# Graph attention: leaky scores from two broadcast rows, and heads in two groups

### What does this kernel compute?

```python
for h in range(Ws.shape[0]):
    Wx = x @ Ws[h] + Wb[h]
    d = Wx.shape[-1]
    s = Wx[v_tgt] @ a_w[h, :d] + Wx[v_src] @ a_w[h, d:] + a_b[h]
    s = jax.nn.leaky_relu(s, negative_slope=0.2)
    alpha = _segment_softmax(s, v_tgt, n)
    outs.append(jax.ops.segment_sum(alpha[:, None] * Wx[v_src], v_tgt, num_segments=n))
...
x = _layernorm(x + _L1_gnn_ref(x, edge_index, L1_gnn_Ws, L1_gnn_Wb, L1_gnn_a_w, L1_gnn_a_b), axis=-1)
```

### What was edited?

Let s be the source's score and t the target's. Before, a tile was max(s + t, 0.2 (s + t)). The new kernel writes it as max(0.8 s, -0.8 t) + 0.2 s and leaves out the term t, which is constant in a row. The rows 0.8 s and 0.2 s are both broadcast, and one VectorE instruction makes a tile from them. As two rows of all heads would need twice the memory, the loop goes over four heads for all eight blocks and then over the other four, whose rows are loaded over the first ones. The columns -0.8 t come out of the row matmul, now with 32 weight columns instead of 8, and are turned over by eight transposes behind the first block of the feature matmul; the 32 column matmuls are gone. ScalarE no longer makes 0.2 (s + t), writes the exponential in place (z has 5 buffers, PSUM and turned tiles 3 each), copies every turned tile, and scales the heads by the reciprocals of the denominators that VectorE makes. GpSimd adds them to x behind its 40 scatters.

```diff
-    c.fold = c.early[:, at + 2 * HEADS:at + (2 + 2 * FB) * HEADS].rearrange("p (n f h) -> p n f h", n=2, f=FB)
+    c.fold = c.early[:, at + 2 * HEADS:at + (2 + 4 * FB) * HEADS].rearrange("p (f n h) -> p f n h", n=4, f=FB)
...
-            for n in (1, 0):
+            known(nc.vector.memset(c.fold[:, :, 3, :], 0.0))
+            for n, to in ((1, 1), (0, 2)):
                 known(nc.vector.tensor_tensor(
                     each, c.w_s, c.a_w[:, :, n * DH:n * DH + DH].unsqueeze(1).to_broadcast([P, FB, HEADS, DH]),
                     ALU.mult))
-                known(nc.vector.tensor_reduce(c.fold[:, n, :, :], each, AX, ALU.add))
+                known(nc.vector.tensor_reduce(c.fold[:, :, to, :], each, AX, ALU.add))
+            known(nc.vector.tensor_scalar(c.fold[:, :, 0, :], c.fold[:, :, 1, :], 0.8, None, ALU.mult))
+            known(nc.vector.tensor_scalar(c.fold[:, :, 1, :], c.fold[:, :, 1, :], 0.2, None, ALU.mult))
+            known(nc.vector.tensor_scalar(c.fold[:, :, 2, :], c.fold[:, :, 2, :], -0.8, None, ALU.mult))
...
     TILES = NB * HEADS
-    ZS, ES, PS = 4, 3, 2
-    ON_DVE = (2, 6)
+    ZS, TS, PS = 5, 3, 3
...
+
+    s_rows = c.nc.dram_tensor("s_rows", [2 * HEADS, N], F32, kind="Internal").ap()
...
-        s_all = sbo("s_all", [P, HEADS, N])
+        s_high = sbo("s_high", [P, GROUP, N])
+        s_low = sbo("s_low", [P, GROUP, N])
+
+        def load_scores(sp, h):
+            j = h % GROUP
+            for to, row in ((s_high, h), (s_low, HEADS + h)):
+                sp.dma_start(to[:, j, :], s_rows[row, :].partition_broadcast(P)).then_inc(s_arrived[j], 16)
+
...
+            row_ps = psum(c, "row_ps", [SCORES, 2, D], stack)
...
-                sp.dma_start(s_rows, s_row[:]).then_inc(s_stored, 16)
+                sp.dma_start(s_rows, s_row[0:2 * HEADS, :]).then_inc(s_stored, 16)
                 sp.wait_ge(s_stored, 16)
-                for h in range(HEADS):
-                    sp.dma_start(s_all[:, h, :], s_rows[h, :].partition_broadcast(P)).then_inc(s_arrived[h], 16)
+                for h in range(GROUP):
+                    load_scores(sp, h)
...
-                        last = nc.tensor.matmul(row_ps[:, half, :], c.fold[:, 1, f, :],
+                        last = nc.tensor.matmul(row_ps[:, half, :], c.fold[:, f, :, :],
                                                 x_t[:, f, half * D:half * D + D], start=(f == 0), stop=(f == FB - 1))
                 last.then_inc(rows_ready, 1)
                 for b in range(NB):
-                    for f in range(FB):
-                        last = nc.tensor.matmul(col_ps[:, b, :], x_t[:, f, b * P:b * P + P], c.fold[:, 0, f, :],
-                                                start=(f == 0), stop=(f == FB - 1))
-                last.then_inc(cols_ready, 1)
-                for b in range(NB):
+                    if b == 1:
+                        pe.wait_ge(rows_taken, 1)
+                        for k in range(NB):
+                            last = nc.tensor.transpose(col_ps[:, k, :], s_row[:, k * P:k * P + P],
+                                                       c.ident[0:SCORES, 0:SCORES])
+                        last.then_inc(cols_ready, 1)
...
-                dve.wait_ge(t_ready, 1)
-                nc.vector.tensor_scalar(t_low[:], t_j[:], 0.2, None, ALU.mult).then_inc(t_ready, 1)
...
-            sum_ps = [psum(c, f"sum_ps{b}", [P, 2, D], stack) for b in range(2)]
+            head = c.early[:, PS * N:PS * N + 2 * GROUP * DH].rearrange("p (s d) -> p s d", s=2)
+            turn_ps = [psum(c, f"turn_ps{b}", [P, NB, P], stack) for b in range(TS)]
+            sum_ps = [psum(c, f"sum_ps{b}", [P, GROUP, DH + 1], stack) for b in range(2)]
...
+            def place(n):
+                g, b, j = n // (NB * GROUP), n // GROUP % NB, n % GROUP
+                return b, g * GROUP + j, j
+
+            def own(u):
+                g, b = u // NB, u % NB
+                return c.x[:, b, g * GROUP * DH:(g + 1) * GROUP * DH]
 
             @block.gpsimd
             def _(pool):
                 scatter_records(c, SCATTERED, TE)
+                for u in range(UNITS - 1):
+                    pool.wait_ge(heads_out, u + 1)
+                    nc.gpsimd.tensor_tensor(own(u), own(u), head[:, u % 2, :], ALU.add).then_inc(heads_added, 1)
 
...
+                for h in range(GROUP, HEADS):
+                    sp.wait_ge(sloped, NB * GROUP - GROUP + h % GROUP + 1)
+                    load_scores(sp, h)
...
-                def slope(n):
-                    b, h = n // HEADS, n % HEADS
-                    if b == 0:
-                        act.wait_ge(s_arrived[h], 16)
-                    if n >= ZS:
-                        act.wait_ge(probs_ready, n - ZS + 1)
-                    nc.scalar.activation(z[:, n % ZS, :], s_all[:, h, :], ACT.Identity, bias=t_low[:, h, b:b + 1],
-                                         scale=0.2).then_inc(sloped, 1)
-
                 def exponential(n):
                     act.wait_ge(topped, n + 1)
-                    if n >= ES:
-                        act.wait_ge(probs_turned, n - ES + 1)
-                    nc.scalar.activation(prob[:, n % ES, :], z[:, n % ZS, :], ACT.Exp, bias=top[:, n:n + 1],
+                    nc.scalar.activation(z[:, n % ZS, :], z[:, n % ZS, :], ACT.Exp, bias=top[:, n:n + 1],
                                          scale=-1.0).then_inc(probs_ready, 1)
 
...
-                    nc.scalar.copy(prob_t[:, n % PS, :, :], turn_ps[n % 2][:]).then_inc(turned_by[n % HEADS in ON_DVE], 1)
-
-                slope(0)
-                slope(1)
+                    nc.scalar.copy(prob_t[:, n % PS, :, :], turn_ps[n % TS][:]).then_inc(probs_out, 1)
+
+                def scale_heads(u):
+
+                    act.wait_ge(dens_ready, u + 1)
+                    if u >= 2:
+                        act.wait_ge(heads_added, u - 1)
+                    for j in range(GROUP):
+                        last = nc.scalar.activation(head[:, u % 2, j * DH:j * DH + DH], sum_ps[u % 2][:, j, 0:DH],
+                                                    ACT.Copy, scale=den[:, u % 2, j:j + 1])
+                    last.then_inc(heads_out, 1)
+
                 for n in range(TILES):
-                    if n + 2 < TILES:
-                        slope(n + 2)
                     exponential(n)
-                    if n and (n - 1) % HEADS not in ON_DVE:
+                    if n:
                         take_turned(n - 1)
+                    if n > GROUP and n % GROUP == 3:
+                        scale_heads(n // GROUP - 1)
                 take_turned(TILES - 1)
+                scale_heads(UNITS - 1)
                 root(act)
...
-                    if n >= 2:
-                        pe.wait_ge(turned_by[(n - 2) % HEADS in ON_DVE], taken(n - 2))
+                    if n >= TS:
+                        pe.wait_ge(probs_out, n - TS + 1)
                     for k in range(NB):
-                        last = nc.tensor.transpose(turn_ps[n % 2][:, k, :], prob[:, n % ES, k * P:k * P + P],
-                                                   c.ident[:])
+                        last = nc.tensor.transpose(turn_ps[n % TS][:, k, :], z[:, n % ZS, k * P:k * P + P], c.ident[:])
                     last.then_inc(probs_turned, 1)
 
                 def add_up(n):
-                    b, h = n // HEADS, n % HEADS
-                    pe.wait_ge(turned_by[n % HEADS in ON_DVE], taken(n))
-                    if b >= 2 and h == 0:
-                        pe.wait_ge(heads_out, b - 1)
-                    at = (h % 4) * (DH + 1)
+                    u, (b, h, j) = n // GROUP, place(n)
+                    pe.wait_ge(probs_out, n + 1)
+                    if u >= 2 and j == 0:
+                        pe.wait_ge(heads_out, u - 1)
                     for k in range(NB):
-                        last = nc.tensor.matmul(sum_ps[b % 2][:, h // 4, at:at + DH + 1], prob_t[:, n % PS, k, :],
-                                                wx[:, k, h, :], start=(k == 0), stop=(k == NB - 1))
+                        last = nc.tensor.matmul(sum_ps[u % 2][:, j, :], prob_t[:, n % PS, k, :], wx[:, k, h, :],
+                                                start=(k == 0), stop=(k == NB - 1))
                     last.then_inc(sums_ready, 1)
...
+                def slope(n):
+
+                    b, h, j = place(n)
+                    if b == 0:
+                        dve.wait_ge(s_arrived[j], 32 * (h // GROUP + 1))
+                    if n >= ZS:
+                        dve.wait_ge(probs_turned, n - ZS + 1)
+                    nc.vector.scalar_tensor_tensor(z[:, n % ZS, :], s_high[:, j, :], t_j[:, h, b:b + 1], s_low[:, j, :],
+                                                   ALU.max, ALU.add).then_inc(sloped, 1)
+
                 def highest(n):
 
-                    b, h = n // HEADS, n % HEADS
                     dve.wait_ge(sloped, n + 1)
-                    if b == 0:
```

(93 more changed lines are left out.)

### Where does the old version spend its time?

The page is one execution under the profiler, slowest core; times in us unless marked ns, Lnnn a source line. Parts: engine busy times, 40 slices in busy tenths (PEclk is TensorE's granted clock), DMA queues, the critical chain, the costliest instruction groups (busy, mean ns, idle before and its releaser), DMA issues. The chain is left out here.

```text
span 1540.5 us, 22563 instructions
## 1 busy us (share of the span) xinstructions
PE 1389.5 (90%) x6840; PEld 827.7 (54%) x6850; DVE 1134.6 (74%) x2016; ACT 779.7 (51%) x1997; POOL 711.1 (46%) x752
## 2 busy tenths in 40 slices
PE   5589899899997989999787699999999999985998
PEld 3245587644443568999784444444444444433443
DVE  8976588771307379999725599999999999996023
ACT  2155355300000269888614288787878788861100
POOL 0000299537760056000004588888888888840000
PEclk9889999999998889898858899999999999997999
DMA  8992000100000302300011544445444544401001
GB/s 234 57 171 92 1 1 1 46 9 16 15 15 0 110 11 42 49 1 1 1 37 41 188 155 150 143 145 154 146 141 151 153 144 142 150 25 45 18 14 41
DMA packets 96901, 117.82 MB, mean 76 GB/s; under 512 B 50057, under 2 KB 78153, under 8 KB 96785
## 3 DMA queue, kind: packets, MB, share of 16 engines
q1 hardware_dynamic: 80433, 44.83, 15.8%
q0 software_dynamic: 16352, 71.55, 15.0%
HBM read 96.02 MB, written 11.55 MB: 70 GB/s over the span
## 5 line engine op out<-in xcount | busy, mean ns | idle before, releaser
L637 POOL DMA_INDIRECT records<-recs,place_i x136 | 143.2, 1053 | 134.0 <-POOLq L871 55.3
L431 POOL TENSOR_SCALAR hot_i<-iota_row,il 128x128 f32<-128x128 bf16 x125 | 108.0, 881 | 179.1 <-DVE il L453 172.2
L1437 POOL DMA_INDIRECT far<-far_rows,far_node x150 | 167.3, 1115 | 44.4 <-issue 24.5
L1043 PE MATMUL sum_ps<-wx,early_weights 128*128 128x65 f32 x1024 | 138.1, 294 | 12.2 <-DVE early_weights L1075 12.2
L1043 PEld LDWEIGHTS sum_ps<-wx,early_weights 128*128 128x128 f32 x1024 | 135.9, 214 | 13.8 <-DVE early_weights L1075 13.8
L1585 ACT ACTIVATE far<-far,recs 128x128 f32<-128x128 f32 x450 | 138.6, 386 | 0.0
L367 PE MATMUL perm_ps<-hot_high,hot_low 128*128 128x400 f32 x272 | 97.4, 522 | 21.3 <-ACT hot_high L237 21.3
L747 PE MATMUL gcn_ps<-pair,hs 128*128 128x512 f32 x256 | 112.0, 600 | 3.2 <-DVE hs L815 3.2
L1482 PE MATMUL near_ps<-near_parts,hot_t 128*128 x450 | 88.1, 333 | 10.7 <-DVE hot_t L1614 10.6
L1574 ACT ACTIVATE pair<-f_ps,recs 128x256 f32<-128x256 f32 x150 | 72.1, 481 | 50.5 <-PE s_ps L1518 50.5
L530 PE MATMUL built_ps<-hot_i,hot_j 128*128 128x256 f32 x400 | 94.4, 379 | 0.0
(11 more groups left out here) (337 smaller groups left out, 3254.2 us busy)
## 6 DMA issues: line engine op xcount, KB each, us to landing
pair<-zeros SPq DMA_DIRECT2D x1, 8576.0 KB
places<-local_rows SPq DMA_DIRECT2D x75, 64.0 KB, 3.8
s_all<-s_rows SPq DMA_DIRECT2D x8, 512.0 KB, 8.2
records<-empty_record SPq DMA_DIRECT2D x1, 2925.0 KB, 63.0
far<-far_rows,far_node POOLq DMA_INDIRECT x150, 4.7
recs<-in_edge_attr SPq DMA_DIRECT2D x1, 2176.0 KB, 26.7
records<-recs,place_i POOLq DMA_INDIRECT x136, 2.2
w_gcn<-in_L_gnn_W_gcn SPq DMA_DIRECT2D x2, 1024.0 KB, 7.7
```

Of the source, the lines that this page charges most:

```text
L431: nc.gpsimd.tensor_scalar(hot_i[:, g % 2, k, 1, :], c.iota_row[:], il[:, t + k:t + k + 1], None, ALU.is_equal).then_inc(hot_i_ready, 1)
L637: c.nc.gpsimd.indirect_dma_start(c.rows[:, :], bass.IndirectOffsetOnAxis(ap=c.place_i[:, t:t + 1], axis=0), c.recs[:, t, :], None).then_in ...
L1043: last = nc.tensor.matmul(sum_ps[b % 2][:, h // 4, at:at + DH + 1], prob_t[:, n % PS, k, :], wx[:, k, h, :], start=(k == 0), stop=(k == NB ...
L1437: nc.gpsimd.indirect_dma_start(far[:, u % UNROLL, k, :], None, c.far[:, :], bass.IndirectOffsetOnAxis(ap=far_node[:, t:t + 1], axis=0)) \
```

### How long did it take before?

| | |
|---|---|
| Timed executions, median of 3 | 1544.84 us (1543.94 to 1546.96) |
| Span of the profiled execution, a run of its own | 1540.5 us |
| PE / DVE / ACT / POOL busy over the span | 90% / 74% / 51% / 46% |
| Mean granted TensorE clock | 0.937 |
| First block of the attention, from the row matmuls to its end | about 504.6 to 551 us |
| Second block, the loop over 64 tiles and the norm | 551 to 774.5 us |

### Faster or slower?

New time over old: 0.9824, so faster.

The changed kernel takes 1519.08 us (median of 4 runs, 1518.32 to 1519.72) against 1545.45 us before on the same chip (1543.94 to 1546.96): a ratio of 0.9824, 95% interval 0.9808 to 0.9841. The forecast was 1518 us.

The account below looks back on a forecast made before the run. VectorE was taken to pace the loop, TensorE close behind and bounding it almost equally after the change. 1544.8 - 16 (loop) - 10 (first block) = 1519 us; the prediction was 1518 us, range 1505 to 1532.

Parts of the forecast that it names:

- The first block: First block of the attention: without the 9.42 us of column matmuls it should end about 10 us sooner.
- the feature matmuls' slow start: First block: feature matmuls, 30.60 us long before, would run straight away, perhaps without their slow start.
- TensorE at 2.61 us as the floor of the loop: Loop: TensorE at the full clock starts a tile every 2.61 us and would bound the changed loop almost equally.
- VectorE near it: Loop: VectorE's tile falls to about 2.6 us, 2.75 with the norm's statistics in the second half.
- VectorE's sum: Loop before the change: VectorE's work adds up to about 3.07 us a tile, against some 3.2 measured.
- The wait for GpSimd: Loop, tile 15: ScalarE waits some 12 us for GpSimd's first addition behind its scatters; TensorE's clock may drop.
- The rest just moves forward: Work behind the attention: it only starts earlier, with no gain or loss of its own.
- the loop's total: Loop of 64 tiles: about 173 us instead of 206 without the wait, about 16 us net gain with it.

### Why was the prediction right?

**The outcome, 26 us faster, has two sources and one loss.** The first block of the attention is 11.2 us shorter because 32 matmuls of 8 columns are gone. The loop of 64 tiles is 15.5 us shorter. There VectorE, which set the pace before at 3.07 us a tile and was disturbed now and then, has less to do, so that a tile takes 2.61 us, TensorE's own pace, in the first half and 2.69, VectorE's, in the second. And the loop loses 22.5 us by one wait for GpSimd: 19.5 us of waiting and slow tiles behind it. With the additions to x put back on VectorE, and nothing else changed, the kernel took 1501.5 us instead of 1519.08.

**Each part, by a run of its own.** The last column is from the traces: the first block for the columns, the loop's block for the others.

| what was changed by itself | timed, us | traced, us |
|---|---|---|
| columns by transposes instead of matmuls (1531.76 to 1519.08) | -12.7 | -11.4 |
| in the kernel before, head work in three pieces (1546.63 to 1533.76) | -12.9 | -7.2 |
| no turned tile copied by VectorE, few buffers (1512.26 to 1503.28) | -9.0 | -6.6 |
| no pass 0.2 (s + t) on ScalarE (1515.72 to 1512.26) | -3.5 | -7.0 |
| deeper buffers (1503.28 to 1501.5) | -1.8 | -0.1 |
| additions to x on GpSimd (1501.5 to 1519.08) | +17.6 | +17.7 |
| sum | -22.3 | -14.6 |
| measured (1545.45 to 1519.08; both blocks) | -26.4 | -26.8 |

The parts were measured in different surroundings and need not add up. Two more parts were not run alone. Where nothing stands between them, VectorE's passes over a tile repeat every 2.46 us before and every 2.35 after, where the second no longer stands right behind the first, whose result it needs; 64 times 0.11 is 7 us. And the multiplication of the division, 0.7 us on VectorE for eight tiles, moved to ScalarE: 8 times 0.7 is 5.6. Together this estimate gives 12.6 us, and the traces leave 12.2.

**The first block: right, and near in size.** I expected 10 us from the missing column matmuls and the feature matmuls' slow start. The traces show 11.2 us; with the columns put back the kernel was 12.7 us slower, the block took 48.5 us again instead of 37.2, and the feature matmuls took 30.71 us instead of 28. The eight transposes took 0.68 us where 1 was reckoned. The slow start is in the granted clock: 0.83 while the small matmuls ran and 0.84 for the 19 us behind them, against 1.00 without them.

**TensorE at 2.61 us as the floor of the loop, and VectorE near it: right.** I read the floor from two turns 2.61 us apart at the full clock, and the first half ran at it outside the wait. For VectorE I reckoned 2.75 us a tile in the second half, with the norm's statistics; it took 2.69 there, and VectorE was busy 38.9 of 39 us.

**What held the loop before: VectorE's sum, right; the rest, not explained.** I summed VectorE's work to 3.07 us a tile, against 3.2 measured, and gave no reason for the difference. In the trace, four of six groups of eight tiles took 24.5 to 24.6 us, which is 3.07 a tile. The other two and tiles 56 to 60 took 8.1 us more in all, and VectorE stood 8.9 us waiting for tiles that TensorE had yet to turn. TensorE for its part had waited seven times, up to 1.8 us, for a copy that stood behind VectorE's head work of 2.5 us. Behind such a gap sixteen instructions of multiplication took 3.68 us at a granted clock of 0.51, and 1.90 at the full clock. By the Trainium skill, page "TensorE: Matmul & The Clock Gate", Part 1, the array runs at either 1.2 or 2.4 GHz; the trace agrees with that ratio (3.68 / 1.90 = 1.9). So the two engines held each other up on top of VectorE's sum. That the one piece of head work is what does it is not shown: in three pieces, with the same sum, it made the kernel before 12.9 us faster (1533.76 us), but nine gaps of 10.1 us in all and a clock of 0.89 remained. With copies and additions on VectorE and few buffers, VectorE was busy 119.6 of 120 us, the clock stayed at 1.00 and the tile took 2.83 us.

**The wait for GpSimd: right in kind, too small.** I reckoned 12 us, from scatters that end 55 us into the block and a ScalarE that needs the first addition at 44. ScalarE did begin to wait at 583.8, 44 us in, but the scatters ended 62.7 us in, and the wait was 19.5 us. I had taken the scatters' speed as given. A scatter whose issue begins inside one of VectorE's passes takes up to 1 us more, and this befell 13 of 40 instead of 7.

**The rest just moves forward: wrong by 3 us.** The work behind the attention took 769.1 us instead of 766.0. The same code took 764.7 to 766.0 us in the three kernels whose loop ended last, at 764.7 us or later, and 767.5 to 773.1 in the seven others. The two traces run alike, 26.8 us apart, up to about 800 us in the kernel after; then the same 56 TensorE instructions in 20 us get a granted clock of 0.78 instead of 0.88:

```profile
826.80:846.80 20.00, 13.47 (x56) 9.10 (x56) 11.87 (x8) 9.94 (x19) 18.02 (x20) 0.88 0.22 79
```

```profile
800.00:820.00 20.00, 15.01 (x56) 10.60 (x56) 11.82 (x8) 10.05 (x19) 18.01 (x20) 0.78 0.22 79
```

What decides that clock there was not tried.

**Why the loop's total held all the same: two errors that cancelled.** Without the wait the loop was forecast to be 33 us shorter (173 instead of 206) and with it 16, which leaves 17 us for the wait and what the clock would lose behind it; 12 were named for the wait itself, and nothing for the rest. In the trace the wait and the slow tiles behind it cost 22.5 us. Without them the loop's block would have been 185.4 us, 38 shorter than the 223.5 before; this is an estimate from the pace of the tiles around. Both terms were some 5 us too small, and they have opposite signs: 16 us were forecast for the loop and 15.5 came. That the total was met so closely is luck; that the loop would win despite the wait is not.

### What carries over to other kernels?

Before work is moved to an idle engine, look at what already stands in that engine's program: GpSimd had 40 scatters to issue, and 15 additions of 0.7 us behind them, with a buffer of two, cost 22.5 us by the pace of the tiles, where the same additions on the busy VectorE cost 4.8; the timed runs of the two kernels lie 17.6 us apart. The price of a wait is read from the pace of the tiles around it, slow ones behind it included, and not from the wait's own length. Where two engines run close to each other's pace, read how long each group of tiles takes and not only the mean: the groups that nothing disturbs show which engine's sum sets the pace, and the others what disturbs it. And small matmuls of 8 columns ahead of large ones cost the large ones too, here 2.7 us.

### What did the runs show that I had not expected?

**VectorE and GpSimd hold each other up.** A scatter's issue takes 0.97 us alone. Of the 40 in the loop, 7 took over 1.2 us before, 13 after, and 19 in the run with the additions on VectorE; from first start to last end they took 55.7, 62.7 and 69.4 us. The timeline after shows a held one and a free one:

```profile
582.91 1.21 DVE L1086 CUSTOM_DVE_ANT_0 z<-pair,z 128x1024 f32<-128x1024 f32 x1
583.00 1.96 POOL L637 DMA_INDIRECT records<-recs,place_i  x1 [0.30 <-issue]
...
585.26 1.27 DVE L1086 CUSTOM_DVE_ANT_0 z<-pair,z 128x1024 f32<-128x1024 f32 x1
585.27 0.97 POOL L637 DMA_INDIRECT records<-recs,place_i  x1 [0.30 <-issue]
```

All 39 long ones of the three traces begin 0.03 to 0.72 us after the start of a VectorE instruction with two inputs in SBUF: either pass over a tile or, once, the addition to x. But for the first scatter of the block in the two later kernels, the extra time is what is left of that instruction, less 0.11 to 0.14 us (above, 1.12 us were left and 0.99 came on top). Where both start within 0.1 us it goes either way: the scatter is held, or it takes 0.97 us and the pass some 0.06 longer, as above at 585.26. Three scatters that began 0.08 to 0.19 us into a copy out of PSUM took 0.97, and so did all ten from 590.07 us on, while VectorE stood. So it counts how the rhythm of the scatters, one every 1.27 us, meets that of VectorE's passes, and not only how busy VectorE is: before, it was busy 56.5 of the 59 us from 551 to 610, and held 7.

It works both ways: groups by line of the kernel after between 620 and 733 us (busy us, mean ns, idle before), then of the run with the additions on VectorE between 660 and 700 us.

```profile
L1086 DVE CUSTOM_DVE_ANT_0 z<-pair,z 128x1024 f32<-128x1024 f32 x42 | 56.3, 1342 | 0.0
...
L998 POOL TENSOR_TENSOR x_sb<-x_sb,early_weights 128x256 f32<-128x256 f32 x10 | 11.4, 1137 | 94.9 <-ACT early_weights L1028 94.9
```

```profile
L1083 DVE CUSTOM_DVE_ANT_0 z<-pair,z 128x1024 f32<-128x1024 f32 x15 | 18.3, 1217 | 0.0
```

With GpSimd adding, the mean of VectorE's second pass is 1342 ns, and 1217 without. An addition takes 1.14 us beside VectorE and 0.7 alone. One such pair in the timeline after:

```profile
649.11 1.14 POOL L998 TENSOR_TENSOR x_sb<-x_sb,early_weights 128x256 f32<-128x256 f32 x1 [9.33 <-ACT early_weights L1028]
649.58 1.75 DVE L1086 CUSTOM_DVE_ANT_0 z<-pair,z 128x1024 f32<-128x1024 f32 x1
```

By the Trainium skill, page "SBUF — State Buffer", section "SBUF: two separate sides", VectorE shares one pair of SBUF ports with GpSimd, and one of its instructions with two SBUF inputs and a GpSimd instruction that reads SBUF exclude each other for their whole length. The trace agrees for this pair: the pass that starts at 649.58 and should take 1.22 us ends at 651.33, that is 1.22 us after 650.11, and the addition ends at 650.25, within 0.14 us of it.

**TensorE's clock stood some gaps and not others.** In the kernel with copies and additions on VectorE and few buffers, fourteen waits for a VectorE copy that together made 8.5 us, none over 1.0 us, went with a granted clock of 1.00. In the kernel before with its head work in three pieces, nine of up to 1.3 us (10.1 us together) went with 0.89, and in the kernel before itself seven of up to 1.8 us (12.2 us together) with 0.87. The gaps are those of the whole loop, the clock that of the stretch from 600 us on, to 720, 750 and 750 us. The kernels differ in more than these gaps, so this is what went together and no rule.
